# Two-branch transformer block: norm chains moved between rotations and into the window attention, gates and table loads moved in the last MLP

### What does this kernel compute?

```python
xn = _layernorm(x)
x = x + _L0_attn_ref(xn, ...) + _L0_ffn_ref(xn, ...)

def _layer(x, wqkv, qs, ksc, wo, lg, lb, w1, b1, w2, b2):   # twice
    h = shift_token(x)                       # half of the features from the token before
    q, k, v = jnp.split(h @ wqkv, 3, axis=-1)            # 8 heads of 64
    q = l2norm(q) * qs
    k = l2norm(k) * ksc
    q, k = rotary_xpos(q, k)
    o = local_attention(q, k, v)             # windows of 64, own and the one before, softmax
    x = x + o.transpose(0, 2, 1, 3).reshape(b, n, INNER) @ wo
    h = shift_token(x)
    mu = h.mean(-1, keepdims=True)
    var = h.var(-1, keepdims=True)
    h = (h - mu) / jnp.sqrt(var + 1e-05) * lg + lb
    a, g = jnp.split(h @ w1 + b1, 2, axis=-1)            # 341 each
    return x + (a * jax.nn.gelu(g, approximate=False)) @ w2 + b2
```

### What was edited?

In the rotation loop the chunk-0 norm steps come one pair earlier and chunk 0's keys are scaled there; two feature tiles are now scaled by one instruction, from two banks or from two halves of one. Values are projected between the steps of the norm chain, and the first scores come right behind. Chunk 1's norm steps come between and after the first two maxima, and its spreading and scaling inside tile 1 of the window attention. The other branch's hidden pieces of chunk 0 come one tile later, the last one behind the loop on VectorE. In the last MLP the first chunk's gates, gating and output product are moved ahead of the second chunk's layernorm, with an own table load before and another behind; the load at the end of layer 0's MLP moves behind layer 1's first raw copies. The output is turned in the banks of the last products.

```diff
@@
...
 
-        def side_n(l, c, k):
-            return (l * CHUNKS + c) * 4 + k
+        def side_n(l, c, two):
+            return (l * CHUNKS + c) * 2 + two
+
+        def side(c):
+
+            return bank[:, 6:8, :] if c == 0 else bank[:, 6, :].rearrange("p (e q) -> p e q", e=2)
 
...
...
-                        pe.wait_ge(side_free, side_n(l, 0, 3) + 1)
+                        pe.wait_ge(side_free, side_n(l, 0, 1) + 1)
+                        pe.wait_ge(turned, rows_pair(l, 0, B_QK - 1) + 1)
+                    if t == CHUNK_TILES[1][0]:
+                        pe.wait_ge(side_free, side_n(l, 1, 1) + 1)
                         pe.wait_ge(turned, rows_pair(l, 1, B_QK - 1) + 1)
-                    if t == CHUNK_TILES[1][0]:
-                        pe.wait_ge(side_free, side_n(l, 1, 3) + 1)
@@
...
 
-                def window_attention(l):
+                def window_attention(l, spread_norms):
 
...
                     for t in range(TILES):
-                        if t == 1:
-                            pe.wait_ge(side_free, side_n(l, 1, 3) + 1)
                         if t in (1, 2):
...
                             keep_warm(WINDOW_WARM[t - 1], head_bank[t - 1])
+                        if t == 1:
+                            spread_norms(1, 0)
                         if 1 < t + 1 < TILES:
                             window_scores(l, t + 1)
-                            if l == 0:
-                                a_hidden(0, t - 1)
+                        if l == 0 and t >= 2:
+                            a_hidden(0, t - 2)
                         if t == TILES - 1 and l:
...
                             window_turn(l, t - 1)
-                        if l == 0 and t == TILES - 2:
+                        if t == 1:
+                            spread_norms(1, 1)
+                        if l == 0 and t == TILES - 1:
                             a_hidden(0, 3)
...
...
...
                         pe.wait_ge(rt_rdy, l * CHUNKS + c + 1)
-                        if c or k >= 2:
-                            pe.wait_ge(side_free, n - 1)
-                        pe.matmul(bank[:, 4 + 2 * (k % 2), 0:w], seln[:, k * P:(k + 1) * P], rT[:, c, o:o + w], start=True,
-                                  stop=True).then_inc(side_full, 1)
+                        if c or two:
+                            pe.wait_ge(side_free, side_n(l, c, two))
+                        for e, k in enumerate((2 * two, 2 * two + 1)):
+                            mm = pe.matmul(side(c)[:, e, 0:w], seln[:, k * P:(k + 1) * P], rT[:, c, o:o + w], start=True,
+                                           stop=True, skip_group_check=True)
+                        mm.then_inc(side_full, 1)
 
...
@@
...
                             sum_squares(l, 0, 1)
-                        if k == 4:
+                        if k == 3:
                             turn_sums(l, 0)
...
                         group_out()
+                    else:
+                        pe.wait_ge(a_added, CHUNKS)
+                    values(0)
                     sum_squares(l, 1, 0)
                     sum_squares(l, 1, 1)
+                    keep_warm(VALUES_WARM[l], head_bank[1])
+                    turn_norms(0)
+                    if l == 0:
+                        for w in range(2):
+                            taken(pe, USE0["a_wo"] + w)
+                        for c in range(CHUNKS):
+                            product(USE0["a_ln"] + c, [(center_s[:, :], aT[:, gc(c)])])
+                    values(1)
+                    spread_norms(0, 0)
+                    values(2)
+                    if l == 0:
+                        for c in range(CHUNKS):
+                            taken(pe, USE0["a_ln"] + c)
+                            product(USE0["a_ln_mean"] + c, [(ones_s[:, :], oT[:, 1, gc(c)])])
+                    values(3)
+                    turn_sums(l, 1)
+                    spread_norms(0, 1)
+                    values(4)
                     if l:
-                        pe.wait_ge(a_added, CHUNKS)
-                    for t in range(TILES):
-                        if t == TILES - 1:
-                            keep_warm(VALUES_WARM[l] // 2, head_bank[1])
-                            spread_norms(0, t - 2)
-                            turn_norms(1)
-                        values(t)
-                        if t == 0:
-                            keep_warm(VALUES_WARM[l], head_bank[1])
-                            turn_sums(l, 1)
-                        if l == 0 and t == 0:
-                            for w in range(2):
-                                taken(pe, USE0["a_wo"] + w)
-                            for c in range(CHUNKS):
-                                product(USE0["a_ln"] + c, [(center_s[:, :], aT[:, gc(c)])])
-                        if t == 1:
-                            turn_norms(0)
-                        if t in (2, 3):
-                            spread_norms(0, t - 2)
-                        if l == 0 and t == 2:
-                            for c in range(CHUNKS):
-                                taken(pe, USE0["a_ln"] + c)
-                                product(USE0["a_ln_mean"] + c, [(ones_s[:, :], oT[:, 1, gc(c)])])
-                    spread_norms(0, 3)
-                    for k in range(2):
-                        spread_norms(1, k)
+                        keep_warm(SPREAD_WARM, turn_bank[0])
+                    window_scores(l, 0)
+                    window_scores(l, 1)
+                    turn_norms(1)
                     if l == 0:
                         group_biases()
-                    else:
-                        keep_warm(SPREAD_WARM, head_bank[1])
-                    window_scores(l, 0)
-                    for k in range(2, 4):
-                        spread_norms(1, k)
-                    window_scores(l, 1)
-                    window_attention(l)
+                    window_attention(l, spread_norms)
 
...
@@
...
                         mlp_hidden(0, 1, 1)
+                        mlp_hidden(0, 2, 0)
+                        pe.wait_ge(late_bias, l + 2)
+                        mlp_hidden(0, 2, 1)
                     pe.wait_ge(shift_rdy, l * 4 + 4)
...
                         mlp_hidden(0, 1, 0)
-                    else:
-                        mlp_hidden(0, 2, 0)
-                        pe.wait_ge(late_bias, l + 2)
-                        mlp_hidden(0, 2, 1)
                     pe.wait_ge(ln_copied, l + 1)
...
@@
...
                         mlp_hidden(0, 2, 1)
+                    else:
+                        mlp_output(0)
                     keep_warm(MLP_WARM[l], bank[:, hidden_place(l, 1, 0, 0), :])
...
                     mlp_hidden(1, 0, 1)
+                    if l:
+                        out_turn(0)
                     pe.wait_ge(hidden_gated, tiles + 1)
...
@@
...
                     mlp_hidden(1, 2, 1)
-                    if l:
-                        mlp_output(0)
-                    else:
+                    if l == 0:
                         pe.wait_ge(shift_rdy, 5)
...
@@
...
                         window_probs(l, t)
+                        if t == 0:
+                            copy_norms(l, 1)
                         if t >= 2:
...
@@
...
                             raw_tile(l, 0, k)
+                        act.preload_act_table_set("natural_log_exp_and_others")
                     for k in range(B_QK):
                         raw_tile(l, 1, k)
-                        if k == 4:
+                        if k == 3:
                             guess_norms(l, 0)
                     for t in range(TILES):
-                        if t == TILES - 1:
-                            copy_norms(l, 1)
                         i = values_use(l, t)
...
                         if t == 0:
+                            copy_norms(l, 0)
+                        if t == 3:
                             guess_norms(l, 1)
...
@@
...
                                 act.activation(oT[:, 1, gc(c)], bank[:, i % RING, 0:w], ACT.Square).then_inc(drained[i % RING], 1)
-                        if t == 1:
-                            copy_norms(l, 0)
                         if l == 0 and t == 2:
...
@@
...
                         a_hidden(1, 3)
+                    else:
+                        act.preload_act_table_set("gelu_and_others")
+                        for f in range(len(HID_T)):
+                            mlp_gelu(0, f)
                     act.wait_ge(ln_centred, l + 1)
...
                     act.activation(sq[:, 1, 0:w], turn_bank[0][:, 0:w], ACT.Square).then_inc(ln_copied, 1)
+                    if l:
+                        act.preload_act_table_set("natural_log_exp_and_others")
                     act.wait_ge(ln_mean_rdy, l + 1)
...
                     act.preload_act_table_set("gelu_and_others")
-                    for c in range(CHUNKS):
+                    for c in range(l, CHUNKS):
```

(91 more changed lines are left out.)

### What did one profiled run look like?

The page is one execution under the profiler, slowest core; times in us unless marked ns, Lnnn a source line. Parts: engine busy times, 40 slices in busy tenths (PEclk is TensorE's granted clock), DMA queues, the critical chain, the costliest instruction groups (busy, mean ns, idle before and its releaser), DMA issues.

```text
span 195.8 us, 4166 instructions; the slowest of 8 cores (190.5 to 195.8 us)
## 1 busy us (share of the span) xinstructions
PE 170.7 (87%) x1618; PEld 110.0 (56%) x1618; DVE 125.2 (64%) x273; ACT 112.8 (58%) x302; POOL 22.5 (12%) x34
## 2 busy tenths in 40 slices
PE   7599989997796598999899888999788989988983
PEld 2267747765353243556697755866232457887561
DVE  1466589613789954599943426289996689662362
ACT  2213437699236255398935388766653499943540
POOL 6004691000000000002320000000000003220000
PEclk9958999999699979999999999999999999999999
DMA  5999920014213105300000000144305300000001
GB/s 99 263 336 326 328 100 3 5 42 159 99 54 107 54 0 137 80 3 0 3 0 5 0 2 0 54 152 145 108 27 134 84 0 5 3 2 3 0 0 54
DMA packets 7371, 14.57 MB, mean 74 GB/s; under 512 B 820, under 2 KB 5560, under 8 KB 6968
## 3 DMA queue, kind: packets, MB, share of 16 engines
q1 hardware_dynamic: 7352, 14.31, 23.9%
HBM read 7.09 MB, written 0.26 MB: 38 GB/s over the span
## 4 chain that ended last, share of the span: by engine, by line
PE 46%; DVE 26%; ACT 12%; DMA 8%; issue 6%; SPq 1%; POOL 1%; ACTq 0%; DVEq 0%
PE bank L504 13%; DVE both L1338 5%; PE bank L981 4%; PE bank L853 4%; DMA both<-both 4%; DMA first_s<-first 4%; DVE qk L1349 3%; DVE negb L1429 3%; ACT a_prob L1147 3%; PE bank L762 2%; ACT a_prob L1154 2%; PE bank L498 2%; PE bank L633 2%; PE bank L777 2%; PE bank L575 2%
## 5 line engine op out<-in xcount | busy, mean ns | idle before, releaser
L1338 DVE TENSOR_TENSOR both<-both,tab_s 128x1024 f32<-128x1024 f32 (+2 forms) x16 | 22.1, 1386 | 6.7 <-DMA both<-both 6.7
L490 POOL TENSOR_TENSOR a_prob<-a_prob,recb 128x512 f32<-128x512 f32 x8 | 8.3, 1042 | 135.3 <-DVE recb L1453 135.3
L1073 ACT ACTIVATE both<-bank,first_s 128x256 f32<-128x256 f32 (+2 forms) x32 | 16.4, 512 | 11.2 <-PE bank L504 6.4
L1147 ACT ACTIVATE a_prob<-bank,negb,inv_norm 128x128 f32<-128x128 f32 x40 | 17.9, 471 | 8.3 <-DVE negb L1426 7.1
L504 PE MATMUL bank<-hT,wb_s 128*128 128x256 f32 (+2 forms) x64 | 20.8, 441 | 0.8 <-DVE hT L1485 0.7
L498 PE MATMUL bank<-idle_s 128*128 128x512 bf16 (+1 forms) x60 | 18.7, 423 | 2.1 <-DVE idle_s L1494 1.2
L504 PEld LDWEIGHTS bank<-hT,wb_s 128*128 128x128 f32 x64 | 11.6, 198 | 6.3 <-issue 2.1
L981 PE MATMUL bank<-hT,w_g 128*128 128x256 f32 (+5 forms) x48 | 13.2, 401 | 2.1 <-DVE oT L1672 1.3
L1077 ACT ACTIVATE sq<-bank 128x256 f32<-128x256 f32 (+2 forms) x32 | 13.5, 422 | 0.0
L1349 DVE TENSOR_TENSOR qk<-both 128x512 f32<-128x512 f32 (+2 forms) x16 | 12.3, 768 | 0.0
L1154 ACT ACTIVATE a_prob<-bank,negb,inv_norm 128x128 f32<-128x128 f32 x32 | 12.3, 497 | 0.0
(11 more groups left out here) (181 smaller groups left out, 344.4 us busy)
## 6 DMA issues: line engine op xcount, KB each, us to landing
both<-both SPq DMA_DIRECT2D x16, 128.0 KB, 2.1
both<-both SPq DMA_DIRECT2D x12, 160.0 KB, 2.2
wb_s<-wb SPq DMA_DIRECT2D x2, 768.0 KB, 16.8
tab_s<-tabs SPq DMA_DIRECT2D x1, 1280.0 KB, 14.8
late_s<-late SPq DMA_DIRECT2D x1, 1152.0 KB, 20.7
fold_s<-fold SPq DMA_DIRECT2D x1, 1098.0 KB, 17.7
vS<-vB SPq DMA_DIRECT2D x4, 256.0 KB, 3.1
both<-both SPq DMA_DIRECT2D x4, 192.0 KB, 2.8
```

Of the source, the lines that this page charges most:

```text
L1073: act.activation(both[:, jb % RAWS // 2, 0, jb % 2, 0:w], bank[:, i % RING, 0:w], ACT.Identity, scale=vec_s[:, g:g + 1]).then_inc(raw_rdy, 1)
L1147: ins = act.activation(prob[:, t % 2, 0, h, :], s_bank[t % 2][:, 0, h * P:(h + 1) * P], ACT.Exp, bias=negb[:, t % 2, 0, h:h + 1], scale=scale,
L1338: dve.tensor_tensor(z, z, tab_s[:, r:r + 2, s].unsqueeze(2).to_broadcast([P, 2, 2, w]), ALU.mult).then_inc(prod_rdy, 1)
```

### How fast was the old version?

| | |
|---|---|
| time, median of 3 | 198.86 us (196.13 to 208.94) |
| profiled execution: its time, and the span of its slowest core | 197.61 us, 195.8 us |
| spans of the 8 cores | 190.5 to 195.8 us |
| granted TensorE clock, the cores' means | 0.955 to 0.982 |
| TensorE busy | 170.7 us (87%), keep-warm matmuls among them (18.7 us) |
| VectorE busy | 125.2 us (64%) |
| ScalarE busy | 112.8 us (58%) |
| chain that ended last, by engine | TensorE 46%, VectorE 26%, ScalarE 12%, DMA 8%, issue 6% |
| multiplying the key norms in (line 1605), 16 operations | 7.1 us, 471 ns each; 5.8 us idle before them, most of it behind line 911 |

### Faster or slower?

Run time went up by 2.4%.

The changed kernel is slower. The ratio to the kernel before is 1.0245, with a 95% interval of 1.0173 to 1.0316. The medians are 202.50 us (199.66 to 213.38, 5 runs) against 196.66 us (195.54 to 208.94, 5 runs); the ratio leaves out executions disturbed by a lower clock on one die (two of the changed kernel's five count), so 0.0245 x 196.66 = 4.8 us is the better figure for the change, with 3.4 to 6.2 us as its interval. The profiled execution took 202.26 us.

The account below looks back on a forecast made before the run. The prediction took a chain, no single engine, to bound the start of each layer's window attention. Its terms, -0.3 + 0.7 + 1.6 - 0.4 = +1.6 us, gave 200.5 us; it put the likeliest time at 199.5 us, within 195.0 to 203.0.

Parts of the forecast that it names:

- sum of +1.6 us: Whole kernel: -0.3 + 0.7 + 1.6 - 0.4 us for layer 1, layer 0, late hidden copy and table load, giving 200.5 us.
- stand in order ahead of the scores of tile 2: Window attention: chunk-1 norm steps, transposes, copy and spread precede tile 2's scores; layer 1's third maxima near 155.8 instead of 157.5.
- Layer 0 up to tile 3: Layer 0 window attention: same give-back as layer 1, with no idle VectorE time in its loop; 0.7 us lost.
- Layer 1 up to tile 3: Layer 1 window attention: first scores start 3 us earlier, most is given back by the fourth maxima; 0.3 us kept.
- The strongest rival: Scalings inside the loop delay both layers 1.5 us beyond the sum; 203.5 us with late hidden copy; slower by over 2%: 0.14.
- The late hidden copy: Layer 0: other branch's last hidden copy moves behind tile 4's last sum, and the first head sum waits; 1.6 us lost.
- The table load between the layers: Between layers 0 and 1: a table load leaves the path; 0.4 us gained.
- The last MLP: Last MLP: first chunk's gates leave the end, but a second 1.28 us load comes before the logarithm; 0.
- The distrust of the own sum: Whole kernel: gains better seen than losses, so likeliest time put at 199.5 us instead of 200.5 us.

### Why the prediction landed where it did

The forecast was a time of 199.5 us within 195 to 203, most likely no change beyond 2%, with a sum of +1.6 us. The measured time is 202.5 us and the ratio 1.0245 (1.0173 to 1.0316), +4.8 us. The direction of the sum was right and the range held the time, but its size was a third of what was measured. A ratio of 1.0245 lies beyond the 2% to which a chance of 0.70 was given, though its interval reaches below 2%; slower by more than 2% had 0.14. That the range held the time is in part luck: the forecast started from 198.86 us for the kernel before, whose median beside the changed kernel was 196.66 us. From 198.86 us the measured change would have led to 203.7 us, outside the range.

- **Main cause.** The norm chain of chunk 1 (norm steps, transposes, copy, spread, two scalings) was moved between the scores of tiles 1 and 2 and into tile 1. With this order alone put back around the first scores the kernel's ratio to before was 1.0000 (0.9954 to 1.0047) instead of 1.0245: as much as the whole 4.8 us. From the maxima of tile 1 to those of tile 3 the changed kernel takes 13.91 us in layer 0 and 11.25 us in layer 1, against 6.86 and 6.50 us; the earlier first scores had gained 6.67 and 2.63 us. The prediction had this mechanism ("stand in order ahead of the scores of tile 2", then two scalings that the fourth maxima wait for).
- **The missing step: TensorE's clock.** The prediction has no term for the clock. TensorE waits 1.85 us for the last norm step, and behind this wait its granted clock falls from 1.00 to 0.50; 32 score matmuls then take 1.99 us and not 1.10 us, twice on the path. By the Trainium skill ("TensorE: Matmul & The Clock Gate", "What's actually happening") the engine runs at 1.2 GHz when idle or cold and at 2.4 GHz when warm; the traces agree on the two levels, with 0.50 behind the wait and 1.00 ahead of it. With 15 keep-warm matmuls per layer in this wait and in the one for the first scaling (1.20 us), and nothing else changed, the clock stayed at 1.00 in the two stretches, they fell to 10.66 and 9.77 us, and the ratio to 1.0065 (1.0022 to 1.0108). So of the 4.8 us, 3.5 us vanish. The 1.3 us that are left cannot be read as what the order costs without the clock: three of the eight cores lost some 3 us to a later fall of the clock in that kernel, and the kernel before has low clock of its own in layer 0, ahead of the maxima of tile 1. On the cores with a full or nearly full clock, from the first rotation to the end, the kernel with the keep-warm matmuls takes 147.6 to 147.7 us and the kernel before 145.3 and 145.7 us. By this estimate, from one execution of each, the new order costs 2 us or a little more, near the +1.6 us of the sum, and the clock the rest of the 4.8 us.
- **Layer 0 up to tile 3** was put at +0.7 us: it was -6.67 + 7.05 = +0.38 us by the medians. The two halves were larger than read, and both hold clock: some 2.5 us of the gain and 3.25 us of the loss. With a full clock on both sides the term is about -4.2 + 3.8 = -0.4 us, so without the clock it would have had the wrong sign.
- **Layer 1 up to tile 3** was put at -0.3 us: it was -2.63 + 4.75 = +2.1 us. This is the term that was mis-sized. The last rotation was to end 1.2 us later and ended 2.5 us later: the two scalings take 0.82 us each, but VectorE also waits 0.52 and 0.55 us in front of them, because each spread stands behind a projection of values in TensorE's order. Behind the maxima of tile 1 the forecast was a loss of 2.7 us (3 us of gain, of which 0.3 us stays); with the clock held it was 3.27 us, and the clock added 1.48 us. The strongest rival, scalings that cost each layer 1.5 us more than the sum has, came near in this layer, which lost 2.4 us more.
- **The late hidden copy** was put at +1.6 us because it stood behind the last sum of tile 4; the stage grew by 1.97 us. The size was near, but the reason only partly right: with the copy alone put ahead of that sum, 0.48 us came back. The product that feeds it had moved too, behind transposes that wait for GpSimd, and ended at 98.7 us in that run, with the head sum at 99.3 us. That the product carries the other 1.5 us is read from this trace; the product alone was not put back.
- **The table load between the layers** was put at -0.4 us, and the stage shrank by 0.37 us (13.10 to 12.73 us).
- **The last MLP** was put at 0: it was +1.31 - 0.53 = +0.78 us up to the last sum and 0.45 us less behind it, so +0.33 us, and with the old order alone all three stages went back. The prediction set one load of 1.28 us against the gates that leave the end. By the traces the load costs only 0.52 us, since 0.79 us were idle there, but hidden products of the first chunk, now ahead of the second chunk's centring, cost another 0.87 us that were not counted, and the end gave back 0.53 and 0.45 us. The Trainium skill ("ScalarE: Activation LUTs", "What ACT_TABLE_LOAD costs") gives about 1283 ns for a load, and the trace agrees with 1.28 us.
- **The distrust of the own sum.** The sum gave 200.5 us and was lowered to 199.5 us, since the gains were easier to see than the losses. The measured time lies on the other side of the sum.

With the chunk-1 chain, the last MLP and the order of the hidden copy put back together, the ratio was 0.9929 (0.9874 to 0.9984): the chunk-0 part and the moved table load are worth about 0.7%, with some 1.4 us of the loss by the late hidden product still in it. Whether a full clock and the old last MLP together would make the whole change pay was not tried, nor whether the kernel before would gain from keep-warm matmuls at its own low stretches.

### What carries over to other kernels?

When work is moved to start a stage earlier, follow what stood ahead of it: a chain over three engines that goes between two products of an in-order engine holds up the next product, even where each piece is 0.2 to 0.6 us long; here it cost 3.80 and 3.27 us in the two layers with a full clock. If that engine is TensorE, look at what it does while it waits; here a new wait of 1.85 us in a stretch of short matmuls cost 3.25 and 1.48 us more in clock. So read the granted clock of every core, of the kernel before too, before costing what comes behind; put fill matmuls into the wait if the chain has to stay, and look at whether the clock then falls elsewhere. An engine's table load is free only where the engine would have been idle for all of it; in front of a logarithm with 0.79 us of idle time a load of 1.28 us cost 0.52 us.

### What did the runs show that was not expected?

- Ahead of each fall of the clock in these stretches the changed kernel's TensorE has no wait longer than 1.85 us. On the slowest core the clock then stood at 0.57 from 76 to 79 us and at 0.50 from 79 to 88 us, and came back between 88 and 91 us. Over the 20 us from 70 to 90 us the cores of the changed kernel show a mean of 0.66 to 0.83, those of the kernel before 0.83 to 1.00; with the keep-warm matmuls all eight show 1.00.
- Held, the clock also took away the differences between the cores in this place: the stage from the maxima of tile 1 to those of tile 2 in layer 0 took 7.0 to 8.3 us on the cores of the changed kernel, and 5.6 us on all 8 with the keep-warm matmuls. They came back later on three cores, where the clock fell behind waits of 0.61 and 1.07 us and the head sum took 2.65 us instead of 1.57 us.
- ScalarE's copy of the turned norms, 0.37 us long, held up the exponentials of tile 1 by about 1 us: the maxima were ready at 75.19 us, the copy waited for TensorE until 75.86 us, and the exponentials began at 76.14 us.
